# A fused six-layer stack on 8 cores: offsets on all partitions, half of the FFN blocks fed from a normalised half, and the imaginary sums on VectorE

### What is the reference?

```python
def attn_stack(x):                       # DEPTH 6, HEADS 8, DIM 128
    for i in range(DEPTH):
        xn = _layernorm(x, ln1_w[i], ln1_b[i])
        q, k, v = xn @ wq[i], xn @ wk[i], xn @ wv[i]       # heads of 16
        attn = softmax(q, -1) @ (softmax(k, -2)^T @ v)     # per head
        x = attn @ wo[i] + bo[i] + x
        xn = _layernorm(x, ln2_w[i], ln2_b[i])
        hdn = xn @ w1[i]                                   # 128 -> 512
        hdn = jnp.where(hdn >= 0, hdn, LEAKY_SLOPE * hdn)
        x = hdn @ w2[i] + x
    return x
x = x + _layernorm(attn_stack(_layernorm(x)))
x = x + _layernorm(spiking_ffn(_layernorm(x)))             # 5 steps
x = x + _layernorm(state_space(_layernorm(x)))             # long convolution by FFT: irfft(u_f * k_f)
x = x + _layernorm(gated_ffn(_layernorm(x)))
```

### Which lines change?

The offsets BO are loaded on all 128 partitions (by a broadcast in the transfer), summed by VectorE once, and centred by GpSimd, one instruction for each layer; the products and copies `offsets_turn`, `output_bias`, `offsets_copy` and `output_bias_copy` on TensorE and ScalarE are gone. In the feed-forward stage of each half, blocks 0 and 1 are computed as before; for blocks 2 and 3 VectorE writes a normalised half XH = XS * RS, TensorE multiplies that, and ScalarE's leaky ReLU reads the product out of PSUM. The semaphores of this stage are split by half and pair. The imaginary sum of the spectra's first group moves from GpSimd to VectorE. The lists of all engines but the transfer queue are reordered.

```diff
-        BO = sb("BO", LAYERS * P, rows=1)
+        BO = sb("BO", LAYERS * P)
-        WSUM, BOT = sb("WSUM", 1 + FB), sb("BOT", LAYERS)
+        WSUM, BOSUM = sb("WSUM", 1 + FB), sb("BOSUM", LAYERS)
-                act.dma_start(BO[:, :], bo).then_inc(s["bo_in"], 16)
+                act.dma_start(BO[:, :], bo.broadcast_to([P, LAYERS * P])).then_inc(s["bo_in"], 16)
+        RAW = ((0,), (0,))
+        NORMED = sum(len(pairs) < 2 for pairs in RAW)
+        def raw(h, f):
+            return f // 2 in RAW[h]
...
 # TensorE
-            def offsets_turn():
-                ... 6 products of BO[0:1, ...] by ONE into pPREP
-            def output_bias(l):
-                mm(pPREP[:, P:2 * P], BOT[:, l:l + 1].broadcast_to([P, P]), CENT).then_inc(s["bm_ps"], 1)
             def hidden(i, f):
...
-                last = mm(hidden_part(h, f), W1F[l][:, f * P:(f + 1) * P], half(XS, h))
+                if not raw(h, f):
+                    pe.wait_ge(s["xh"], l * NORMED + (h + 1 if NORMED == 2 else 1))
+                last = mm(hidden_part(h, f), W1F[l][:, f * P:(f + 1) * P], half(XS if raw(h, f) else XH, h))
 # GpSimd
+            def offset_means():
+                pool.wait_ge(s["bo_sum"], 1)
+                part_done(ts(BOSUM[:, :], BOSUM[:, :], 1.0 / P, 0.0, ALU.mult, ALU.add))
+            def output_bias(l):
+                ts(BM[l][:, :], BO[:, l * P:(l + 1) * P], BOSUM[:, l:l + 1], 1.0 / HEADS, ALU.subtract, ALU.mult).then_inc(s["bm_out"], 1)
-            def imaginary(g):
-                tt(im, im, blocks(PR, g), ALU.add).then_inc(s["imaginary"], 1)
 # ScalarE
-            def offsets_copy():
-            def output_bias_copy(l):
             def leaky(i, f):
...
-                activation(half(HL[f], h), half(HB[f], h), ACT.Prelu, bias=CB[l][:, f:f + 1], alpha=LEAK).then_inc(s["hl"], 1)
+                activation(half(HL[f], h), half(HB[f], h) if raw(h, f) else hidden_part(h, f), ACT.Prelu, bias=CB[l][:, f:f + 1], alpha=LEAK).then_inc(s["hl"][h], 1)
 # VectorE
+            def offset_sums():
+                dve.wait_ge(s["bo_in"], 16)
+                nc.vector.tensor_reduce(BOSUM[:, :], tiles(BO[:, :]), AX.X, ALU.add).then_inc(s["bo_sum"], 1)
+            def normal2(i):
+                h = i % 2
+                dve.wait_ge(s["rs2"], i + 1)
+                tt(half(XH, h), half(XS, h), half(RS[1], h), ALU.mult).then_inc(s["xh"], 1)
             def spectra(g):
...
-                last = tt(re, re, blocks(PI, g), ALU.subtract)
-                if g:
-                    last = tt(im, im, blocks(PR, g), ALU.add)
-                last.then_inc(s["spectra"], 1)
+                tt(re, re, blocks(PI, g), ALU.subtract)
+                tt(im, im, blocks(PR, g), ALU.add).then_inc(s["spectra"], 1)
 # order, TensorE, feed-forward stage of layer 2
-            hidden(4, 0); hidden(4, 1); variance2(4); hidden(4, 2)
-            hidden(4, 3); variance2(5); hidden(5, 2); hidden(5, 0); hidden(5, 1); hidden(5, 3); second(4, 0)
-            second(4, 1); second(4, 2); second(4, 3); second(5, 0); second(5, 1); second(5, 2); second(5, 3)
+            hidden(4, 0)
+            variance2(4); hidden(4, 1); variance2(5); hidden(5, 0); hidden(5, 1); hidden(4, 2); hidden(4, 3)
+            second(4, 0); second(4, 1); second(4, 2); second(4, 3); hidden(5, 2); hidden(5, 3); second(5, 0)
+            second(5, 1); second(5, 2); second(5, 3)
 # order, VectorE, start
-            start(); input_stats(0); input_stats(1); input_norm(0); input_norm(1); row_sums(0, 0); row_sums(0, 1)
-            normal1(0); keys_scale(0); normal1(1); keys_scale(1); decay(); queries_max(0); queries_shift(0)
+            start(); input_stats(0); input_stats(1); input_norm(0); input_norm(1); input_centre(0); offset_sums()
+            normal1(0); keys_scale(0); keys_scale(1); normal1(1); row_sums(0, 0); row_sums(0, 1); queries_max(0)
```

More of the change, by code:

```diff
@@ L234, in build @@
         s["x_in"] = [ctx.enter_context(nc.semaphore(f"x_in{h}")) for h in range(HALVES)]
+        s["h_ps"] = [[ctx.enter_context(nc.semaphore(f"h_ps{h}{pair}")) for pair in range(FB // 2)] for h in range(HALVES)]
+        s["hb"], s["hl"] = ([ctx.enter_context(nc.semaphore(f"{name}{h}")) for h in range(HALVES)] for name in ("hb", "hl"))
         s["attn_in"] = ctx.enter_context(nc.semaphore("attn_in"))
@@ L419, in spectrum @@
                     pe.wait_ge(s["kv"], 3)
[L420 removed]
+                    pe.wait_ge(s["bias_out"], LAYERS)
                 if unit >= 2:
@@ L532, in gated_centre @@
                 last.then_inc(s["gc_ps"], 1)
[L534 to L553, removed]
@@ L559, in _ @@
[L559 to L573, removed]
@@ L574, in _ @@
-            tail_variance(LEFT, 0); second(11, 3); spectrum(0); spectrum(1); tail_variance(LEFT, 1)
-            spiking_first(0, 0); spiking_first(0, 1); spiking_first(0, 3); spiking_first(0, 2)
-            tail_variance(SPIKING, 0); spiking_first(1, 0); spiking_first(1, 2); tail_variance(SPIKING, 1)
-            spiking_first(1, 1); spiking_first(1, 3); spiking_second(0, 0); spiking_second(0, 1); spiking_second(0, 2)
-            spiking_second(0, 3); spiking_second(1, 0); spiking_second(1, 1); spiking_second(1, 2)
@@ L579, in _ @@
-            spiking_second(1, 3); spectrum(2); count(0); count(1); tail_variance(COUNT, 0); tail_variance(COUNT, 1)
-            spectrum(3); spectrum(4); project_in(0); tail_variance(STATES_IN, 0); project_in(1)
-            tail_variance(STATES_IN, 1); spectrum(5); spectrum(6); spectrum(7); spectrum(8); transform(0)
-            transform(1); stream_turn(0); stream_turn(1); inverse(2); inverse(0); inverse(3); inverse(1)
-            offset_product(1); offset_product(0); project_out(0); project_out(1); warm(6); warm(3); warm(1); warm(7)
@@ L584, in _ @@
-            warm(1); shift_turn(0); shift_turn(1); gate(0); key(0); key(1); gate(1); value(0); value(1); warm(1)
-            warm(1); gated_centre(0); gated_centre(1); warm(4); warm(1)
+            start(); warm(1); input_turn(0); warm(1); warm(1); input_turn(1); warm(1); warm(1); variance1(0); warm(1)
+            variance1(1); keys(0); keys(1); warm(1); warm(1); warm(1); queries(0); values(0)
+            hidden_bias_product(0, 0); hidden_bias_product(0, 1); weights_turn(0); queries(1); weights_turn(1)
@@ new lines, in _ @@
+            values(1); context(0); hidden_bias_product(0, 2); hidden_bias_product(0, 3); context(1)
+            hidden_bias_product(1, 0); hidden_bias_product(1, 1); queries_turn(0); merge(0); warm(1); queries_turn(1)
+            hidden_bias_product(1, 2); attend(0); attend(1); hidden_bias_product(1, 3); hidden(0, 0); variance2(0)
+            variance2(1); hidden(0, 1); hidden(1, 0); hidden(1, 1); hidden(0, 2); hidden(0, 3); second(0, 0)
+            second(0, 1); second(0, 2); second(0, 3); hidden(1, 2); hidden(1, 3); second(1, 0); second(1, 1)
@@ new lines, in _ @@
+            second(1, 2); second(1, 3); input_centred_turn(0); variance1(2); input_centred_turn(1); variance1(3)
+            keys(2); keys(3); warm(1); warm(1); warm(1); queries(2); hidden_bias_product(2, 0); values(2)
+            weights_turn(2); queries(3); weights_turn(3); values(3); hidden_bias_product(2, 1)
+            hidden_bias_product(2, 2); context(2); context(3); hidden_bias_product(2, 3); warm(1); queries_turn(2)
+            merge(1); warm(1); queries_turn(3); hidden_bias_product(3, 0); attend(2); attend(3); warm(1); hidden(2, 0)
@@ new lines, in _ @@
+            variance2(2); variance2(3); hidden(2, 1); hidden(3, 0); hidden(3, 1); hidden(2, 2); hidden(2, 3)
+            second(2, 0); second(2, 1); second(2, 2); second(2, 3); hidden(3, 2); hidden(3, 3); second(3, 0)
+            second(3, 1); second(3, 2); second(3, 3); variance1(4); keys(4); keys(5); variance1(5); warm(2)
+            kernel_slices(0); kernel_slices(1); queries(4); values(4); weights_turn(4); queries(5); values(5)
+            weights_turn(5); hidden_bias_product(3, 1); hidden_bias_product(3, 2); context(4); context(5)
@@ new lines, in _ @@
+            queries_turn(4); merge(2); hidden_bias_product(3, 3); queries_turn(5); attend(4); attend(5); hidden(4, 0)
+            variance2(4); hidden(4, 1); variance2(5); hidden(5, 0); hidden(5, 1); hidden(4, 2); hidden(4, 3)
+            second(4, 0); second(4, 1); second(4, 2); second(4, 3); hidden(5, 2); hidden(5, 3); second(5, 0)
+            second(5, 1); second(5, 2); second(5, 3); keys(6); variance1(6); variance1(7); keys(7); kernel_slices(2)
+            kernel_slices(3); queries(6); values(6); weights_turn(6); queries(7); values(7); weights_turn(7)
@@ new lines, in _ @@
+            hidden_bias_product(4, 0); hidden_bias_product(4, 1); context(6); context(7); queries_turn(6); merge(3)
+            hidden_bias_product(4, 2); hidden_bias_product(4, 3); queries_turn(7); attend(6); attend(7); hidden(6, 0)
+            variance2(6); hidden(6, 1); variance2(7); hidden(7, 0); hidden(7, 1); hidden(6, 2); hidden(6, 3)
```

(93 more changed lines are left out.)

123 lines of the change are left out of this document (25 added, 98 removed).

### What does the profiler show before the change?

How to read it: one execution, slowest core, us unless ns; L and a number is a source line. 1 busy time by engine, 2 the same in 40 slices (tenths; PEclk the granted TensorE clock), 3 DMA queues, 4 the chain that set the end, 5 groups by cost and what they waited for, 6 DMA issues and landing times.

```text
span 165.2 us, 2930 instructions; the slowest of 8 cores (164.4 to 165.2 us)
## 1 busy us (share of the span) xinstructions
PE 155.1 (94%) x959; PEld 124.7 (75%) x959; DVE 101.3 (61%) x336; ACT 106.7 (65%) x306; POOL 43.2 (26%) x77
## 2 busy tenths in 40 slices
PE   7999999999999999999999999989999998879991
PEld 2479888887888787878888687858788787755670
DVE  0649566673657473773756474967848566879263
ACT  3477489969957487757866597739768571023681
POOL 1016992375926142330014201220000000600000
PEclk9999999999999999999999999999999999999999
DMA  5799999400000000000000000000000000000002
GB/s 134 155 306 325 338 347 346 158 0 4 0 0 2 4 0 0 2 0 4 2 0 0 4 0 0 0 0 4 2 0 2 0 4 0 0 0 0 4 0 64
DMA packets 2691, 9.12 MB, mean 55 GB/s; under 512 B 242, under 2 KB 1651, under 8 KB 2548
## 3 DMA queue, kind: packets, MB, share of 16 engines
q1 hardware_dynamic: 2530, 8.67, 17.0%
q10 hardware_dynamic: 146, 0.27, 0.4%
HBM read 8.67 MB, written 0.26 MB: 54 GB/s over the span
## 4 chain that ended last, share of the span: by engine, by line
PE 55%; issue 22%; DVE 10%; DMA 5%; ACT 3%; POOL 2%; SPq 1%; DVEq 0%; POOLq 0%
PE PS L269 51%; DMA LAYER<-in_layers 5%; PE PS L273 3%; POOL QN L646 1%; DVE IST L1179 1%; ACT E L691 1%; DVE XS L1035 1%; DVE QMX L1005 1%; DVE QD L1010 1%; DVE MM L1030 1%; POOL E L668 1%; SPq L252 1%; DVE XS L1047 1%; ACT LV L691 1%; ACT RS L691 1%
## 5 line engine op out<-in xcount | busy, mean ns | idle before, releaser
L269 PE MATMUL PS<-XS,W1F 128*128 128x256 f32 x96 | 23.4, 383 | 0.7 <-DVE XS L1035 0.7
L269 PE MATMUL PS<-HL,LAYER 128*128 128x256 f32 x96 | 22.0, 379 | 0.0
L269 PEld LDWEIGHTS PS<-XS,W1F 128*128 128x128 f32 x96 | 17.7, 190 | 5.0 <-issue 2.6
L269 PEld LDWEIGHTS PS<-HL,LAYER 128*128 128x128 f32 x96 | 18.1, 190 | 2.6
L269 PE MATMUL PS<-SQ,MEAN 128*128 128x256 f32 x60 | 17.6, 389 | 0.2
L269 PE MATMUL PS<-ZERO 128*128 128x512 bf16 x57 | 16.6, 430 | 1.2 <-DVE ZERO L946 1.2
L691 ACT ACTIVATE SQ<-XS 128x256 f32<-128x256 f32 x26 | 10.7, 415 | 8.4 <-DVE XS L1047 4.8
L691 ACT ACTIVATE LV<-PS,EPSC 128x256 f32<-128x256 f32 x28 | 13.2, 471 | 4.4 <-PE PS L269 4.3
L640 POOL TENSOR_SCALAR XA<-XN,LAYER 128x256 f32<-128x256 f32 x12 | 6.9, 574 | 33.7 <-DVE XN L994 33.7
L269 PE MATMUL PS<-LAYER,XA 128*128 128x128 f32 x96 | 13.6, 285 | 0.2 <-POOL XA L640 0.2
L269 PEld LDWEIGHTS PS<-LAYER,XA 128*128 128x128 f32 x96 | 11.8, 191 | 2.0 <-POOL XA L640 1.7
(11 more groups left out here) (198 smaller groups left out, 342.1 us busy)
## 6 DMA issues: line engine op xcount, KB each, us to landing
LAYER<-in_layers SPq DMA_DIRECT2D x5, 770.0 KB, 14.2
LATE<-in_tail SPq DMA_DIRECT2D x1, 3137.5 KB, 24.2
LAYER<-in_layers SPq DMA_DIRECT2D x1, 576.0 KB, 8.2
XIN<-in_x SPq DMA_DIRECT2D x2, 128.0 KB, 3.5
CONST<-in_early ACTq DMA_DIRECT2D x1, 256.0 KB, 3.5
out<-QE SPq DMA_DIRECT2D x2, 128.0 KB, 2.0
LAYER<-in_layers SPq DMA_DIRECT2D x1, 194.0 KB, 5.2
STATE<-in_ssm SPq DMA_DIRECT2D x1, 128.0 KB
```

The source lines that it names most:

```text
L269: return nc.tensor.matmul(o, l, r, start=start, stop=stop, skip_group_check=True)
```

### How long did it take before?

| | |
|---|---|
| time, three runs | 167.05, 184.9, 185.3 us |
| time of the profiled execution | 167.33 us |
| its span, slowest core (all cores) | 165.2 us (164.4 to 165.2) |
| TensorE products / weight loads busy | 155.1 us (94%) / 124.7 us (75%) |
| VectorE busy | 101.3 us (61%), 336 instructions |
| ScalarE busy | 106.7 us (65%), 306 instructions |
| GpSimd busy | 43.2 us (26%), 77 instructions |
| granted TensorE clock | full in all 40 slices |
| memory traffic, slices 3 to 7 (8.3 to 29 us) | 306 to 347 GB/s |
| chain that ended last | TensorE 55%, issue 22%, VectorE 10%, DMA 5%, ScalarE 3%, GpSimd 2% |

### What happened to the run time?

The kernel now needs 3.7% more time.

The changed kernel takes 173.3 us (172.06 to 173.89, four runs), the kernel before 167.0 us (two runs, 167.0 and 167.05): ratio 1.037, 95% interval 1.027 to 1.046. It is slower, where 165.1 us was forecast. The profiled execution took 173.45 us. The kernel before has a second state with a lower clock (185 us), the only one it showed on the chip of the first four experiments, so the times of these (where they fell in that state too, from the other runs alone: one of five for the transfer alone, two of four for the offsets loaded later) are set beside 167.0 us and no ratio is given for them.

A forecast was written before the change was run, and what follows sets the result against it. The prediction took chains through TensorE, busy 94% of the span at full clock, to bound the kernel. Gains of 0.8 (start), 0.9 (offset products) and 0.5 us (reordering) sum to 2.2, from 167.3 to 165.1 us; range 162.0 to 167.8.

The forecast's parts named there:

- The start: Start of the kernel: row sums behind the first normalised half gain 1.0 us, less the wider offsets transfer; 0.8 us kept.
- The same step's gain: Start, layer 0: first normalised half at about 10.2 us instead of 11.23, 1.0 us gained.
- The feed-forward stage: Each layer's feed-forward stage: one VectorE pass per half fewer, TensorE's product count unchanged; neither gain nor stall.
- The six offset products: Six layers: each drops one 0.39 us offsets product, counted at 0.15 us each, 0.9 us together.
- the reordering: Instruction lists: 0.5 us gained in all for reordering.
- The inverse: Inverse: GpSimd's 0.97 us sum moves to VectorE; start 0.3 us earlier, second group 0.4 us later, net nothing.
- The strongest way to slower: Six layers: TensorE stalls 0.7 us each, offsets' transfer takes the start's gain; about 170.8 us; slower by over 2%: 0.06.

The follow-up runs named there:

- the first four experiments: Kernel before with broadcast alone: 172.84 us; changed kernel with offsets later: 168.94, 169.09; changed kernel with 20 more warm products: 171.58; offsets later, all four blocks scaled: 178.51.

### Why was the prediction wrong?

The forecast was 165.1 us, the measured time 173.3 us. The main cause of the loss is the transfer that puts the output offsets on all partitions: 384 KB issued at the very start, beside the input. With this one transfer widened in the kernel before, and nothing else, the time rose from 167.0 to 172.8 us (one run). The span of the slowest core grew by 6.4 us, where 2.2 us less was forecast: 4.8 us were lost up to layer 0's first residual, 1.4 us in layer 0's feed-forward stage, and nothing was gained behind it.

- **The start was to gain 0.8 us: the normalised half no longer waits for the large weights (1.0 gained), and of the wider transfer, about 1.1 us at 345 GB/s, only 0.2 was counted, as it would put off weights that are no longer waited for so early.** This is the step that failed, in size and in place. It was not the weights that were waited for, but the input: the second half of the input, issued at the same time from another queue, reached VectorE at 9.89 us instead of 5.15. The 345 GB/s is the rate of later slices; between 4 and 8 us the slowest core moved 64 to 165 GB/s (before the change 113 to 227). A low rate is not the whole of it, as a core that moved 271 to 349 GB/s in that time still got the half 2.2 us later than before. TensorE, with no warm products (products on zeros that keep it busy) left, stood idle for 4.2 us, and its granted clock was at the lower level (0.50) until about 16.4 us. Kept busy by 20 more warm products, it stayed at full clock, the time fell from 173.3 to 171.6 us, and the stretch from the input's first turn to layer 0's first residual was 2.1 us shorter. The metric takes the slowest of 8 cores, so it takes the latest of 8 arrivals: they ranged from 7.4 to 9.9 us. With the offsets loaded behind layer 0's weights, from the queue that also carries the input, the input came at 5.17 us and the kernel took 169.0 us.
- **The same step's gain was real.** With the offsets loaded later, VectorE's first normalised half came at 10.29 us, where 10.2 was estimated and 11.23 was the time before, and the first residual of layer 0 ended at 19.62 us instead of 20.50: 0.9 us for the moved row sums, where 1.0 was estimated.
- The Trainium skill, DMA: Bandwidth & Descriptors, section "Issuing engines are not separate DMA queues", says that transfers started by different engines run on the same 16 DMA engines and interleave. The runs agree: with the transfer from ScalarE's queue widened alone, the second half of the input, from the sync queue, reached VectorE 1.7 to 4.2 us later, core by core (at 7.3 to 9.3 us instead of 5.1 to 6.0).
- **The feed-forward stage was to gain and lose nothing.** That held within 0.2 us from layer 1 on (layer 3: 8.2 us from residual to residual before, 8.0 after, TensorE without a gap). It missed in layer 0, where the stage took 9.2 us instead of 7.8. VectorE's normalised halves and its centring of the input had been placed beside three exponents on GpSimd and took up to 0.67 (each half) and 1.26 us instead of 0.41 and 0.48. In the kernel with the offsets later they took up to 1.21 and 2.07, and the stage 10.3. With the centring moved into VectorE's idle time at the start as well, it was 8.4 us, and the whole kernel equalled the one before (ratio 0.9997); with the exponents moved away instead, both instructions had their usual length. That the same holds for the 1.4 us of the changed kernel is argued from the drawn-out instructions and was not tried by itself.
- The Trainium skill, SBUF — State Buffer, section "Who interferes with whom", says that VectorE shares one pair of ports with GpSimd; that a VectorE instruction with two SBUF inputs contends with a GpSimd instruction that reads SBUF; that a `tensor_scalar` can run in a mode that uses the pair, in which case whoever issues first holds it for the whole instruction; and that an instruction with at most one SBUF input outside such a mode does not contend. The trace of the kernel with the offsets later agrees: the two centring instructions took about 1.03 us each, nearly as long as one exponent (3.24 us for three), and the scalings that read PSUM kept 0.41 to 0.42 us even in the kernel before, where an exponent ran beside them.
- **The six offset products were to bring 0.9 us, the reordering 0.5 us.** They brought nothing: from layer 0's second residual to layer 5's first it is 82.7 us before and 83.1 after, and from the start of layer 3's first residual to that of layer 5's 36.22 and 36.25. The 0.39 us product stood where TensorE waited for VectorE's merged weights anyway; for the reordering the forecast had no row.
- **The inverse was to come out even**, and did: from the last normalisation ahead of the transform (that of the spiking network's count) to the odd half of the inverse it is 14.15 us before, 14.23 after.
- **The strongest way to slower** was named as stalls on the normalised half in all six layers, with the transfer merely taking back the start's gain. From layer 1 on the stalls did not come, and the transfer did most of the loss: its place in the forecast was that of a side remark. The 170.8 us given for this way does not follow from its own terms either: six times 0.7 us and the 0.8 us of the start, on top of 165.1, are 170.1 us.

### What carries over to other kernels?

Something added to the first microseconds of a kernel competes with the input, here even from another queue; price it by the rate of those very microseconds and ask what else is in flight, not by whether its own reader waits. Put constants that are needed later behind the transfers on which the first computation waits, and look at the latest core, not the middle one. When instructions are re-ordered, look at what GpSimd does beside VectorE's SBUF-to-SBUF work, and judge a shortened list by the path: here 24 products and 10 VectorE instructions fewer moved nothing, even when both causes of the loss were out of the way.

### What was not expected of the hardware?

- Between 4 and 8 us the transfer engines of the slowest core were 30 to 87% busy at 64 to 165 GB/s, with 275 to 351 GB/s from 9 us on; the kernel before shows the same dip (113 to 227 GB/s). Why one core moves so little there and another 271 to 349 GB/s is open. The 384 KB broadcast took 8.5 us from issue to landing, and 8.8 us when it was issued behind the first weights.
- A wait for a 128 KB half of the input costs more than its length: with the broadcast alone, the core with the input 1.64 us later ended 4.5 us later, with a mean clock of 0.978 instead of 1.000.
- VectorE's two 0.24 us instructions from SBUF took 2.07 us beside GpSimd's exponents in the kernel with the offsets later, in all eight cores (2.07 to 2.08), and 1.26 us in all eight cores of the changed kernel.
